# A three-stage decoder layer on 8 cores: first loads reordered, values bias loaded in four parts, time-bias chain two steps later

## The edit

The loads are issued in another order, with the same bytes: piece 8 is now issued ahead of `tril`, the deltas, the mask, the context, the second `x` load and all small weights. The values bias is loaded in four parts of 128 KB with a semaphore each. The weights of the cross-attention values (`wv2`) get a semaphore of their own. The tasks of the time bias (`deltas`, `values_and_times`, `values_copy`, `distances`, `time_log`, `mask_bias`) run two steps later, `time_bias` one step later and waiting for the small weights. ScalarE scales the query bias before it splits the third piece, not after.

```diff
+            def values_bias_in(u):
+                sp.dma_start(vb_sb[:, u * D:(u + 1) * D], v_b[u * D:(u + 1) * D].partition_broadcast(P))\
+                  .then_inc(vb_loaded[u], 16)
...
             sp.dma_start(qkb_sb[:, :, :], qk_b).then_inc(qkb_loaded, 16)
-            piece(2)
-            sp.dma_start(vb_sb[:, :], v_b.partition_broadcast(P)).then_inc(vb_loaded, 16)
-            piece(3)
-            piece(4)
+            values_bias_in(0)
+            for i in range(2, 6):
+                piece(i)
+            values_bias_in(1)
+            for i in range(6, 9):
+                piece(i)
             sp.dma_start(tril_sb[:, :], tril).then_inc(tril_loaded, 16)
+            sp.dma_start(wv2_sb[:, :, :], wv2).then_inc(wv2_loaded, 16)
+            piece(9)
+            values_bias_in(2)
+            piece(10)
             times_in(0)
             context_in(0)
-            for i in range(5, 8):
+            for i in range(11, 14):
                 piece(i)
+            values_bias_in(3)
+            piece(14)
+            x_parts_in(1)
             for dst, src in SMALL:
                 sp.dma_start(dst[:], src).then_inc(w_small, 16)
...
-            x_parts_in(1)
-            for i in range(8, len(RAW)):
-                piece(i)
+            piece(15)
             sp.dma_start(x_res[:, :, :], x[0]).then_inc(xr_loaded, 16)
...
                 if g == 0:
-                    pe.wait_ge(w_small, N_SMALL)
+                    pe.wait_ge(wv2_loaded, 16)
...
-                turn(values_and_times, n, 3, STEPS)
+                turn(values_and_times, n, 5, STEPS)
...
-            for i in range(PIECES_FIRST):
+            for i in range(PIECES_FIRST - 1):
                 weight_hi(i)
             act.wait_ge(qkb_loaded, 16)
             act.mul(qb_scaled[:, :], qkb_sb[:, 0, :], float(HD) ** -0.5).then_inc(qb_set, 1)
             act.wait_ge(qb_set, 1)
+            weight_hi(PIECES_FIRST - 1)
...
-                turn(values_copy, n, 4, STEPS)
+                turn(values_copy, n, 6, STEPS)
...
-                turn(distances, n, 4, STEPS)
+                turn(distances, n, 6, STEPS)
...
-                turn(time_log, n, 5, STEPS)
+                turn(time_log, n, 7, STEPS)
...
-                if n == 0:
-                    dve.wait_ge(vb_loaded, 16)
+                if n < VU:
+                    dve.wait_ge(vb_loaded[u], 16)
...
             def time_bias(g):
+                if g == 0:
+                    dve.wait_ge(w_small, N_SMALL)
...
-                turn(time_bias, n, 7, STEPS)
+                turn(time_bias, n, 8, STEPS)
...
-                turn(mask_bias, n, 5, STEPS)
+                turn(mask_bias, n, 7, STEPS)
...
-                turn(deltas, n, 0, STEPS)
+                turn(deltas, n, 2, STEPS)
```

More of the change, by code:

```diff
@@ L148, in decoder_layer @@
         ve, lnv, rs0, nt, nu, rstd = (sb(n, [3, G]) for n in ("ve", "lnv", "rs0", "nt", "nu", "rstd"))
-        qkb_loaded, vb_loaded, tril_loaded = sem("qkb_loaded"), sem("vb_loaded"), sem("tril_loaded")
+        qkb_loaded, tril_loaded, wv2_loaded = sem("qkb_loaded"), sem("tril_loaded"), sem("wv2_loaded")
+        vb_loaded = [sem(f"vb_loaded{u}") for u in range(VU)]
         w_small = sem("w_small")
@@ L176, in decoder_layer @@
         LN_OPS = 2 + 3
-        SMALL = [(wv2_sb, wv2), (wk2_sb, wk2), (kmask_sb, kmask), (wq2_sb, wq2), (ident_sb, ident), (wo_sb, wo)]
+        SMALL = [(wk2_sb, wk2), (kmask_sb, kmask), (wq2_sb, wq2), (ident_sb, ident), (wo_sb, wo)]
         N_SMALL = 16 * (len(SMALL) + 2)
@@ L262, in _ @@
             sp.dma_start(tbw_sb[:, :], tbw.partition_broadcast(P)).then_inc(w_small, 16)
-            x_parts_in(1)
-            for i in range(8, len(RAW)):
-                piece(i)
+            piece(15)
             sp.dma_start(x_res[:, :, :], x[0]).then_inc(xr_loaded, 16)
-            for i in range(len(RAW), len(PIECE_ORDER)):
+            for i in range(16, len(PIECE_ORDER)):
                 piece(i)
```

## The computation

```python
# 1: self attention, 16 heads of 64, softmax over the QUERY axis
q, k, v = x @ q_w + q_b, x @ k_w + k_b, x @ v_w + v_b
attn = softmax(q @ k.T / 8, axis=query)
x = layernorm(x + concat(attn @ v) @ l_w.T + l_b)
# 2: cross attention, 16 heads of 16, 4 key/value heads, with a bias of time
ct = cumsum(deltas)
bias = w_time * log1p(abs(ct[:, None] - ct[None, :])) + (1 - mask) * -1e9
x = layernorm(x + softmax((x @ Wq) @ (ctx @ Wk).T / 4 + bias) @ (ctx @ Wv) @ Wo)
# 3: feed-forward and five spiking steps
y = square(relu(x @ W_fc.T)) @ W_proj.T
x = layernorm(x + spikes(y) / 5)
```

## Baseline

| | before |
|---|---|
| time, median of 3 runs | 334.31 us (333.9 to 335.35) |
| profiled execution: span, slowest core | 332.3 us |
| spans of the 8 cores | 323.7 to 332.3 us |
| PE, VectorE, ScalarE, GpSimd busy | 86%, 61%, 64%, 28% |
| moved by DMA in the span | 13.10 MB |
| of that in the first 75 us | 10.13 MB |

### Its profile

The page is one execution under the profiler, slowest core; times in us unless marked ns, Lnnn a source line. Parts: engine busy times, 40 slices in busy tenths (PEclk is TensorE's granted clock), DMA queues, the critical chain, the costliest instruction groups (busy, mean ns, idle before and its releaser), DMA issues.

```text
span 332.3 us, 6943 instructions; the slowest of 8 cores (323.7 to 332.3 us)
## 1 busy us (share of the span) xinstructions
PE 286.7 (86%) x2360; PEld 244.7 (74%) x2360; DVE 203.6 (61%) x665; ACT 212.3 (64%) x810; POOL 93.3 (28%) x113
## 2 busy tenths in 40 slices
PE   8794998879999979999999999999899899867510
PEld 7684887768877957888887898988777766756410
DVE  2442267656435484284546444658879789959776
ACT  3654677566988857797776767787757687332300
POOL 1111124201135121114522331253404345313300
PEclk9797699999999999999999999999999999979955
DMA  7869233030000011000000200000000000000000
GB/s 129 280 123 328 84 81 96 1 98 0 2 0 19 3 52 46 1 2 0 19 3 0 65 0 2 1 3 2 1 2 0 35 0 3 32 0 3 32 0 32
DMA packets 8530, 13.10 MB, mean 39 GB/s; under 512 B 1840, under 2 KB 2864, under 8 KB 8496
## 3 DMA queue, kind: packets, MB, share of 16 engines
q1 hardware_dynamic: 8496, 12.67, 13.3%
HBM read 11.61 MB, written 1.05 MB: 38 GB/s over the span
## 4 chain that ended last, share of the span: by engine, by line
PE 55%; DVE 21%; issue 7%; ACT 5%; SPq 5%; DMA 3%; POOL 2%; POOLq 0%; DVEq 0%; ACTq 0%
PE bank_qk L298 14%; PE bank_y L303 10%; PE bank_scores L362 5%; PE bank_hc L372 4%; PE bank_scores L303 4%; PE bank_hc L298 4%; DMA y_sb<-in_weights 3%; DVE p_sb L817 3%; PE bank_pt L456 3%; PE bank_y L298 3%; PE bank_qk L432 2%; DVE charge L856 2%; DVE bn L716 2%; DVE x L737 2%; SPq L260 2%
## 5 line engine op out<-in xcount | busy, mean ns | idle before, releaser
L628 ACT ACTIVATE p_sb<-p_sb,negmax 128x128 f32<-128x128 f32 x128 | 49.6, 393 | 7.7 <-DVE negmax L817 7.5
L964 POOL TENSOR_TENSOR h_lo<-h_sb,h_hi 128x256 fp32r<-128x256 f32 x32 | 25.4, 795 | 92.5 <-ACT h_hi L657 92.5
L933 POOL TENSOR_TENSOR vn<-v_sb,rsum 128x256 f32<-128x256 f32 x32 | 22.8, 712 | 95.8 <-DVE rsum L760 95.8
L578 ACT ACTIVATE e_sb<-bank_scores,negmax 128x128 f32<-128x128 f32 x128 | 45.6, 376 | 1.8 <-DVE negmax L754 1.5
L817 DVE CUSTOM_DVE_ANT_0 p_sb<-bank_scores,tbias 128x128 f32<-128x128 f32 x128 | 29.4, 285 | 25.0 <-PE bank_scores L303 21.0
L957 POOL TENSOR_TENSOR p_sb<-p_sb,rsum 128x512 f32<-128x512 f32 x32 | 33.9, 1059 | 3.4 <-DVE rsum L825 2.3
L754 DVE TENSOR_REDUCE negmax<-bank_scores 128x4 f32<-128x512 f32 x32 | 22.0, 689 | 14.6 <-PE bank_scores L362 14.4
L303 PE MATMUL bank_y<-wpj_hi,h_lo 128*128 128x256 f32 x64 | 21.4, 334 | 6.9 <-POOL h_lo L964 6.9
L578 ACT ACTIVATION_READ_ACCUMULATOR e_sb<-bank_scores,negmax 128x1 f32 x128 | 27.3, 213 | 0.0
L362 PE MATMUL bank_scores<-q_sb,k_sb 64*128 64x128 f32 x256 | 23.9, 307 | 3.4 <-ACT k_sb L569 2.7
L298 PE MATMUL bank_qk<-x_hi,wqk_lo 128*128 128x256 f32 x112 | 25.3, 308 | 1.6 <-DVE q_lo L807 1.0
(11 more groups left out here) (168 smaller groups left out, 808.2 us busy)
## 6 DMA issues: line engine op xcount, KB each, us to landing
pT<-in_weights SPq DMA_DIRECT2D x5, 256.0 KB, 6.4
x_raw<-in_xT SPq DMA_DIRECT2D x4, 256.0 KB, 4.4
c_raw<-in_cT SPq DMA_DIRECT2D x4, 256.0 KB, 2.9
x<-in_weights SPq DMA_DIRECT2D x4, 256.0 KB, 4.6
x_res<-in_x SPq DMA_DIRECT2D x4, 256.0 KB, 2.6
out<-mem SPq DMA_DIRECT2D x4, 256.0 KB, 2.0
y_sb<-in_weights SPq DMA_DIRECT2D x3, 256.0 KB, 3.0
vb_sb<-in_v_b SPq DMA_DIRECT2D x1, 512.0 KB, 8.4
```

Source lines behind the costliest of these rows:

```text
L578: last = act.activation(e_sb[:, i % 2, hh, b, :], SS[:, hh, b * P:(b + 1) * P], ACT.Exp, bias=negmax1[:, i % 2, n:n + 1], accum_out=sums1[ ...
L628: last = act.activation(p_sb[:, j % 2, h, :], p_sb[:, j % 2, h, :], ACT.Exp, scale=-1.0, bias=negmax2[:, j % 2, h:h + 1], accum_out=sums2[ ...
L933: pool.tensor_tensor(vn[:, i % 2, :, :].rearrange("p b (h d) -> p b h d", h=2), v_sb[:, i // 2 % 2, :, i % 2 * P:(i % 2 + 1) * P].rearrang ...
L964: pool.tensor_tensor(h_lo[:, k % 2, :], h_sb[:, k % 2, :], h_hi[:, k % 2, :].bitcast(F32), ALU.subtract)\
```

## Measured

Faster: a run takes 2.3% less time than it did.

| | before | changed |
|---|---|---|
| time, median of 4 runs | 334.23 us (333.9 to 335.35) | 327.06 us (326.81 to 327.65) |
| ratio | | 0.977, 95% interval 0.974 to 0.980 |
| profiled execution, span of the slowest core | 332.3 us | 324.5 us |
| spans of the 8 cores | 323.7 to 332.3 us | 318.5 to 324.5 us |

The waits of the slowest core of the changed kernel (core 2), first 60 us, in the columns of the earlier trace rows. The row of `lw_hi`, 6.7 us before, has no counterpart; the longest wait of `wqk_hi`, the one for the third piece, has grown from 2.9 to 3.9 us.

A forecast was written before the change was run, and what follows sets the result against it. The prediction took arriving weights to bound the first 55 us. On the slowest core 6.7 + 3.9 - 0.5 - 1.0 = 9.1 us gained; forecast 325.0 us, range 321.5 to 329.5.

The forecast's parts named there:

- The wait of 6.7 us for lw1 goes whole: Start, ScalarE's split of the output projection's second piece: requested ninth, it lands before it is wanted at 21.8 us; 6.7 us gained.
- 15 to 18 was forecast: Landing time in us of the output projection's second piece, at the rates of the first stretch.
- 3.9 us more, as the work behind the wait would run at full clock: Step after PE's idle: about 7.8 us of PE work at half clock takes half at full clock; some 3.9 us gained.
- The moved time-bias matmuls count zero: Time-bias chain in the first steps: its matmuls are moved, not removed, so zero gain.
- 0.5 us for the third piece: Start, where ScalarE already waits 2.9 us: the piece now stands behind 128 KB of values bias; estimated loss 0.5 us.
- the prediction's 2.8 and 4.8: MB in the load queue given as ahead of the output projection's second piece: some 2.8 after the change, 4.8 before.
- The cores draw together near 321 to 323 us: Profile spans of all cores: the fastest, ending at 323.7 us, gains less than the slowest, so they meet near 321 to 323.
- 1 us for a new wait about step 6: About step 6, where piece 15 and the residual input come last: a new, shorter wait, allowed 1 us of loss.
- The other side: Start: wait moves to pieces 10 to 15 or residual input, half clock there, third piece loses 1 us more; 335.5 us; slower 0.03.

## Looking back

### Why the prediction was right, and where its sum missed

**What happened.** The kernel went from 334.23 to 327.06 us because the second piece of the output projection, lw1, now arrives before ScalarE wants it, and PE no longer idles and falls to half clock behind it. With that one load put back behind 4.5 MB, and all the rest of the change kept, the kernel took 334.01 us: all of the gain was gone.

**Direction and size.** 325.0 us was forecast (321.5 to 329.5), 327.06 measured; 9.1 us of gain were summed and 7.2 came. In the profiled executions the slowest core went from 332.3 to 324.5 us, 7.8 less. ScalarE's copies of queries, one for each step of the pipeline, divide that time. From the slowest core of one kernel to that of the other it changed by 1.2 us more up to the first copy (10.94 to 12.11), 5.25 less from the third to the fourth copy (30.64 - 20.41 = 10.23 before, 26.53 - 21.55 = 4.98 changed), 4.85 less from the fourth to the fifth (8.76 to 3.91), 1.15 more two steps later, where the time-bias matmuls now run, and within 0.3 us nothing else.

**The wait of 6.7 us for lw1 goes whole: gone, but worth less, and the largest miss of the sum.** lw1 landed at 13.6 to 18.8 us by core (15 to 18 was forecast), and no core waited for it. On the slowest core that was worth 5.25 us, not 6.7. ScalarE's next copy of attention outputs had no wait behind the long one and now waits 1.44 us for PE. Part of the idle time was there for another reason and had been hidden under the long wait.

**3.9 us more, as the work behind the wait would run at full clock: right.** The step behind the wait lost 4.85 us and gave back 1.15 us for its moved matmuls, 3.7 in all. Before, PE had 0.47 us of work in 25 to 30 us and then ran at a granted clock of 0.50 and 0.58 of full speed in the next two stretches of five; now it keeps 1.00 from 20 to 40 us. The Trainium skill, in "TensorE: Matmul & The Clock Gate", section "HAM oscillation", describes a DMA wait after which the next work starts cold, and the trace before agrees.

**The moved time-bias matmuls count zero: wrong as a rule, harmless in the sum.** With the loads in the old order and only that chain two steps later, the kernel took 332.47 us, 1.8 less. The matmuls took 1.60 us at full clock in place of 2.98 at half. Once lw1 is early no core has a half-clock stretch there, so this gain is already within the 3.9 us. The chain has another part that the prediction did not see: it makes the new order possible. With the new order and the old lags the kernel took 333.9 us, as GpSimd stood idle until 24.3 us for the triangular matrix and the deltas ahead of the first normalised values, and PE waited 6.6 us for those. Neither half of the change brings what both do.

**0.5 us for the third piece, which now stands behind a 128 KB part of the values bias: too small.** The first copy of queries came 1.2 us later on the slowest core and some 2 us later in the median of the eight (8.6 to 10.7 us). 0.5 us for 128 KB is a rate of some 260 GB/s. But the bias part is one 1 KB of memory read by all 128 partitions, and while it was under way the rate was low: 165 GB/s in the mean of eight cores from 5 to 10 us, against 252 GB/s when the same packets were read from 128 different rows. That kernel took 324.49 us; with the third piece simply requested first it took 325.05 us, what had been forecast for the change. The intervals of these two ratios (0.962 to 0.975 and 0.968 to 0.976) overlap or touch that of the change (0.974 to 0.980), so the 2 us in the time are likely rather than shown, and part of them may be luck with the clock (last section); the earlier first copies are shown. Against the kernel before, most cores had made up the loss by the third copy (median 18.9 us before, 18.7 changed), as the fourth piece no longer stands behind all 512 KB of the bias; on the slowest core 1.1 us were left.

**The sum on the slowest core.** Measured, it is 5.25 for the wait, 3.7 for the clock, less 1.2 for the third piece and nothing for a new wait: 7.8 us and not 9.1. The wait fell 1.45 us short and the third piece cost 0.7 us more, while the 1 us allowed for a new wait was not needed. Two small slips did no harm: 334.3 less 9.1 is 325.2 and not 325.0, and what stands ahead of lw1 is 2.6 MB in place of 4.5 MB; the prediction's 2.8 and 4.8 count lw1 itself.

**The cores draw together near 321 to 323 us: in part.** Their spans went from 323.7 to 332.3 us to 318.5 to 324.5 us; the fastest gained 5.2 us, more than was thought. The 6 us that are left between core 0 and core 2 have two causes that the prediction did not have. On cores 1, 2 and 7, whose first copy came last (11.5 to 12.1 us), PE fell to half clock behind the wait for the third piece, and the next two steps took 9.3 to 9.4 us; the other five kept their clock, and those steps took 7.9 us. These three ended last (323.5 to 324.5 us). So the third piece has a price in clock too: core 2 lost 2.9 us against core 0 to its first copy and 1.5 us in the two steps behind it. The slowest core before had such a stretch as well. The other 1.7 us came later (last section).

**1 us for a new wait about step 6: it did not come.** On the slowest core the steps around it run as before or with the moved matmuls alone. The allowance was not groundless: with the third piece requested first, one core of eight waited 1.6 us for a later piece, until 39.5 us.

**The other side, a wait that only moves to later pieces (335.5 us): not with both halves of the change.** No core waited for a piece between the fourth step and ScalarE's copy of the second group's `x` in step 7. From that copy to its end a core took 277 to 279 us in both kernels, so no wait moved behind it either. With the order alone something like it did come, not for a piece but for the small inputs that the order had put back.

### What to carry to other kernels

Rank the loads at the start by the moment each is first waited for, and include the small inputs of side chains. If a late chain's input is moved back, move the chain back too, and look which engine would stand in front of other work for it. Price a wait by the step it lengthens, not by its own length, and add the half-clock work behind it. Keep a load that spreads one short row over all partitions from standing ahead of a piece that is waited for, or try a copy of the row per partition in memory: here the first landed late and the second did not.

### What the runs showed of the hardware

**Reading one place went slower than reading as many bytes from many.** With 128 KB of bias read from one 1 KB, on all eight cores, the DMA engines moved 165 GB/s in the mean of the cores from 5 to 10 us, at a busy share of 0.83; with the same packets from different rows they moved 252 GB/s at 0.94. At the extreme, core 2, it was 60 GB/s at a share of 0.77. The first part of the bias landed 6.9 us after its request in the median, and 4.8 us when read from different rows. Two more kernels with the same first loads as the changed one (lw1 late again; the old lags) moved 150 and 133 GB/s. Whether the cause is one place within a core's memory, or a meeting of the cores, was not separated.

**The same idle time does or does not cost the clock.** In the changed kernel PE works 4.9 us of the 5.3 before, then idles 1.6 us before the first transposes of group 0, on cores 0 and 2 alike, and then runs the same instructions. Core 0 first, then core 2, in order of time:

```profile
55.26 0.66 PE L431 MATMUL bank_y<-ident_sb,x 128*128 128x128 f32 x4 [1.61 <-DVE x L750]
55.85 0.71 PE L374 MATMUL bank_scores<-q_sb,k_sb 64*128 64x128 f32 x8
56.67 1.97 PE L444 MATMUL bank_qk<-x1T,wq_sb 128*128 128x256 f32 x8
```

```profile
59.60 0.66 PE L431 MATMUL bank_y<-ident_sb,x 128*128 128x128 f32 x4 [1.60 <-DVE x L750]
60.18 0.72 PE L374 MATMUL bank_scores<-q_sb,k_sb 64*128 64x128 f32 x8
61.01 3.65 PE L444 MATMUL bank_qk<-x1T,wq_sb 128*128 128x256 f32 x8
```

The eight matmuls of the queries take 1.97 us on core 0 and 3.65 us on core 2, which drops to a granted clock of 0.66 in the mean of 60 to 65 us. Three cores of that execution (1, 2 and 3) lost such 1.7 us there and five did not. In the eight profiled executions of this document the same matmuls took 3.2 us or more on ten of 64 cores, and 2.0 us on the others. The time of a kernel is that of its slowest core, so one such draw can lengthen it: with it the changed kernel's core 2 ended last. "TensorE: Matmul & The Clock Gate" of the Trainium skill, section "What's actually happening", says that the gate's window runs freely of the kernel's start, so that one program meets it at different phases; that fits these two cores, and no run here isolates it.
